# Edge network of a graph kernel: mixing in rows, norm weight on GpSimd; a last sweep with kept one-hots

**Profile.** How to read it: one execution, slowest core, us unless ns; L and a number is a source line. 1 busy time by engine, 2 the same in 40 slices (tenths; PEclk the granted TensorE clock), 3 DMA queues, 4 the chain that set the end, 5 groups by cost and what they waited for, 6 DMA issues and landing times.

```text
span 15485.1 us, 229741 instructions
## 1 busy us (share of the span) xinstructions
PE 11195.4 (72%) x49229; PEld 7523.9 (49%) x49230; DVE 9467.8 (61%) x26798; ACT 6190.5 (40%) x12956; POOL 9302.5 (60%) x9349
## 2 busy tenths in 40 slices
PE   6999996888888888888888887333334555554775
PEld 4777774555555555555555554222223343433554
DVE  4333335888888888888888887333334333334886
ACT  1222223777777777777777775000000111110000
POOL 5666664666666666666666663777776777774000
PEclk9999998888888888889888898555555555555555
DMA  4555554344444444444434342111111222222111
GB/s 149 187 187 187 187 187 148 121 123 121 121 122 122 122 121 122 121 123 122 122 121 123 121 123 70 25 25 25 25 25 33 47 47 46 47 47 51 49 49 40
DMA packets 903508, 1530.65 MB, mean 99 GB/s; under 512 B 190915, under 2 KB 511460, under 8 KB 901797
## 3 DMA queue, kind: packets, MB, share of 16 engines
q1 hardware_dynamic: 590788, 885.95, 17.2%
q0 software_dynamic: 312672, 644.17, 16.8%
HBM read 1134.45 MB, written 394.93 MB: 99 GB/s over the span
## 4 chain that ended last, share of the span: by engine, by line
PE 43%; ACT 17%; POOL 11%; issue 11%; DMA 8%; DVE 6%; DVEq 2%; ACTq 0%; POOLq 0%; SPq 0%
POOL arena L1173 11%; ACT arena L827 10%; PE psum L967 10%; DMA arena<-table,idx_blk 8%; PE psum L1010 6%; PE psum L956 5%; PE psum L1030 5%; PE psum L1019 4%; PE psum L1032 3%; PE psum L1002 3%; PE psum L1043 3%; DVE acc L431 3%; ACT arena L833 2%; PE psum L1106 2%; PE psum L1114 2%
## 5 line engine op out<-in xcount | busy, mean ns | idle before, releaser
L1173 POOL DMA_INDIRECT arena<-table,idx_blk x6464 | 6329.3, 979 | 2268.1 <-issue 1837.2
L431 DVE TENSOR_TENSOR acc<-acc,psum 64x128 f32 (+2 forms) x6464 | 2039.2, 315 | 2371.1 <-PE psum L956 1712.4
L827 ACT ACTIVATE arena<-arena 128x128 f32<-128x128 f32 x6464 | 2621.1, 492 | 12.3 <-DVE arena L642 12.3
L956 PE MATMUL psum<-arena 128*64 128x128 f32 x6464 | 1588.1, 427 | 1348.6 <-DMA arena<-table,idx_blk 1339.9
L956 PEld LDWEIGHTS psum<-arena 128*64 128x64 f32 x6464 | 1266.3, 224 | 1770.6 <-issue 1758.0
L1173 POOL DMA_INDIRECT arena<-table1q,idx_dst x1616 | 1809.2, 1120 | 492.7 <-issue 492.7
L1010 PE MATMUL psum<-arena,wvu 128*128 128x512 f32 x3232 | 1969.6, 696 | 0.0
L1220 POOL TENSOR_TENSOR arena<-arena,mb 128x1024 f32<-128x1024 f32 x404 | 954.1, 2362 | 1684.6 <-DVE arena L650 1684.6
L577 DVE SCALAR_TENSOR_TENSOR arena<-psum,cols,arena 128x512 f32<-128x512 f32 x1616 | 1205.1, 746 | 592.8 <-ACT arena L833 588.3
L967 PE MATMUL psum<-ke,arena 64*128 64x256 f32 x3232 | 1526.8, 651 | 0.4 <-DMA arena<-in_edge_t 0.4
L1002 PE MATMUL psum<-ident,arena 128*128 128x128 f32 x6464 | 1123.9, 301 | 380.8 <-ACT arena L827 380.8
(11 more groups left out here) (170 smaller groups left out, 15351.2 us busy)
## 6 DMA issues: line engine op xcount, KB each, us to landing
kept_keys<-arena SPq DMA_DIRECT2D x404, 512.0 KB, 2.6
arena<-kept_keys SPq DMA_DIRECT2D x404, 512.0 KB, 3.9
arena<-in_edge_t SPq DMA_DIRECT2D x808, 128.0 KB, 3.0
kept_hot<-arena SPq DMA_DIRECT2D x404, 256.0 KB, 3.4
arena<-table,idx_blk POOLq DMA_INDIRECT x6464, 2.5
arena<-kept_hot SPq DMA_DIRECT2D x404, 256.0 KB
kept_rows<-arena SPq DMA_DIRECT2D x404, 132.0 KB, 1.7
arena<-kept_rows SPq DMA_DIRECT2D x404, 132.0 KB, 2.1
```

Of the source, the lines that this page charges most:

```text
L431: V.tensor_tensor(at_, at_, sums, ALU.add).then_inc(added, 1)
L827: A.activation(to, at_, ACT.Identity, bias=shift[z][:, n:n + 1], scale=rstd[z][:, n:n + 1]).then_inc(normed, 1)
L956: last = M.matmul(psum[0:D, z, t * WIN:(t + 1) * WIN], rows[s][:, t, :], onehot[z][:, t, :], start=True, stop=True)
L1173: K.indirect_dma_start(out=dst[:, t, :], out_offset=None, in_=table, in_offset=bass.IndirectOffsetOnAxis(ap=idx[:, t:t + 1], axis=0)).then ...
```

**Timings so far.**

- median of 3 runs: 15473.94 us
- profiled execution: time: 15486.93 us
- profiled execution: span: 15485.1 us
- PE busy: 11195.4 us (72%)
- VectorE (DVE) busy: 9467.8 us (61%)
- ScalarE (ACT) busy: 6190.5 us (40%)
- GpSimd (POOL) busy: 9302.5 us (60%)
- TensorE's mean granted clock: 0.761

**Task.**

```python
def L1(x, src, dst, edge_feature, ...):          # 4 heads, D = O = 64
    for h in range(4):
        K_v, V_v = x @ Kv2v[h], x @ Vv2v[h]
        K_E, V_E = edge_feature @ Ke2v[h], edge_feature @ Ve2v[h]
        q_i = K_v[dst]
        alpha = concatenate([q_i * K_v[src], q_i * K_E], axis=1) * scale
        gate = sigmoid(_ln(alpha, ln_g[h], ln_b[h]))
        m = concatenate([V_v[src], V_E], axis=1)
        m = (m @ Wu[h] + bu[h]) * gate
        m = leaky(_ln(m @ Wm[h] + bm[h], mln_g[h], mln_b[h]))
        heads.append(segment_sum(m, dst))
    ...

def L3(feat, beta, src, dst):
    nh = l2_normalize(feat)
    e = beta[0] * sum(nh[src] * nh[dst], axis=-1)
    p = exp(e - segment_max(e, dst)[dst])
    p = p / segment_sum(p, dst)[dst]
    return segment_sum(feat[src] * p[:, None], dst)

x = layernorm(x + L0(x, ...)); x = layernorm(x + L1(x, ...))
x = layernorm(x + L2(x, ...)); x = layernorm(x + L3(x, ...))
```

**Modification.** In the edge network TensorE takes the gated tile as the stationary operand and the mixing weights as the moving one, so that the mixed values come out with edges on partitions; a fourth product into the same sums adds the centred bias from three bf16 rows. The products of squares with a column of ones, the transposes and two of ScalarE's passes per pair of heads go; ScalarE now squares and copies the rows. VectorE reduces the squares, 65 elements for each of 16 tile-heads, where the last one is a constant. The norm's weight is multiplied in by GpSimd, in a pass ahead of the one that adds the shift. The affine step of a group is counted as two. In the scoring sweep TensorE does the dot products of a group in the same iteration as its transposes, and VectorE scales the scores in the same iteration too. In the weighing sweep one product multiplies the rows of a group with their weights, the unweighted one-hots are read from HBM, and four psum banks are used in place of two. The first table is sent to HBM before the rest of layer 0's preparation. Left out of the diff are the removal of names, a buffer's new place and a count.

```diff
@@ -130,11 +130,11 @@
         vecs = sb("vecs", [D, 6])
         bm_row = sb("bm_row", [1, H, D])
         bm_rest = sb("bm_rest", [1, H, D])
-        bm_cols = sb("bm_cols", [P, 2])
-        mg_cols = sb("mg_cols", [P, 2])
-        bmg_cols = sb("bmg_cols", [P, 2])
-        head_ones = sb("head_ones", [P, 2])
-        eps_o = sb("eps_o", [P, 1])
+        bm_up = sb("bm_up", [1, H, D])
+        bm_part = [sb(f"bm_part{i}", [1, H * D], BF16) for i in range(3)]
+        bm_parts = sb("bm_parts", [3, H * D], BF16)
+        ones3 = sb("ones3", [3, P], BF16)
+        mg = sb("mg", [P, H * D])
         mb = sb("mb", [P, H * D])
         b2 = sb("b2", [P, D])
         beta3 = sb("beta3", [P, 1])
...
@@ -196,11 +195,15 @@
         pen = view(T + 1, [T + 1])
         fwd = view(T, [T])
         seg = view(T, [T])
+        kept_hots = onehot + picked
+        weighted = [fwd[:, s * G * SUM3:(s + 1) * G * SUM3].rearrange("p (t n) -> p t n", t=G) for s in range(U)]
         eq = view(T, [T])
         ends = view(8, [8])
         ids_b = view(2 * P, [2 * P])
         max_b = view(2 * P, [2 * P])
         scr_b = view(2 * P, [2 * P])
+        assert top[0] >= NP + NC * D
+        rows = [view(G * D, [G, D]) for _ in range(U)]
         assert top[0] <= ARENA
 
         top[0] = 2 * G * WIN
@@ -211,13 +214,11 @@
         gate = view(2 * G * P, [2, G * P])
         gm = [view(H * G * P, [H, G, P]) for _ in range(2)]
         o_sb = [view(G * H * D, [G * H, D]) for _ in range(2)]
-        o_fm = [view(G * P, [G, P]) for _ in range(2)]
-        o_sq = [view(G * P, [G, P]) for _ in range(2)]
+        o_sq = [view(G * H * (D + 1), [G * H, D + 1]) for _ in range(2)]
         y = [view(G * H * D, [G * H, D]) for _ in range(2)]
         msg = [view(G * H * D, [G * H, D]) for _ in range(2)]
         st = view(G * H * 6, [G * H, 6])
-        variance = [view(2 * G * H, [2 * G * H]) for _ in range(2)]
-        u = view(2 * G * H, [2 * G * H])
+        var, u = (view(2 * G * H, [2 * G * H]) for _ in range(2))
         d2, sm, m2 = (view(G * H, [G * H]) for _ in range(3))
         rstd = [view(2 * G * H, [2 * G * H]) for _ in range(2)]
         shift = [view(G * H, [G * H]) for _ in range(2)]
...
@@ -479,9 +478,13 @@
             link(V.tensor_reduce(small[0:1, 0:H], bm_row[:, :, :], AX, ALU.add))
             link(V.tensor_scalar(small[0:1, 0:H], small[0:1, 0:H], 1.0 / D, None, ALU.mult))
             link(V.tensor_tensor(bm_rest[:, :, :], bm_row[:, :, :],
-                                 small[0:1, 0:H].unsqueeze(2).to_broadcast([1, H, D]), ALU.subtract), mark="bm_parts")
-            link(V.tensor_scalar(head_ones[:, 1:2], part_f[:, :], float(D), None, ALU.is_ge))
-            link(V.tensor_scalar(head_ones[:, 0:1], part_f[:, :], float(D), None, ALU.is_lt))
+                                 small[0:1, 0:H].unsqueeze(2).to_broadcast([1, H, D]), ALU.subtract))
+            for i in range(3):
+                part = bm_part[i][:, :].rearrange("p (h d) -> p h d", h=H)
+                link(V.tensor_copy(part, bm_rest[:, :, :]), mark="bm_parts")
+                if i < 2:
+                    link(V.tensor_copy(bm_up[:, :, :], part))
+                    link(V.tensor_tensor(bm_rest[:, :, :], bm_rest[:, :, :], bm_up[:, :, :], ALU.subtract))
 
 
             evict("table0", lambda c, ps: V.tensor_tensor(
@@ -535,13 +538,12 @@
                 link(V.tensor_copy(stage[b % 2][:, :, D:ROW1],
                                    node_ps[b % 2][:, 0:BC * H * D].rearrange("p (c n) -> p c n", c=BC)))
                 link(V.tensor_copy(stage[b % 2][:, :, 0:D], xn[:, b * BC:(b + 1) * BC, :]), mark=f"table1{b}")
-            link(V.memset(acc[:, :, :], 0.0))
+            for j in range(64):
+                link(V.memset(acc[:, j // 32, j % 32 * NW // 32:(j % 32 + 1) * NW // 32], 0.0))
             dve.wait_ge(t1_out[0], 32 * 4)
             dve.wait_ge(t1_out[1], 32 * 3)
-            dve.wait_ge(bm_in, 32)
-            link(V.tensor_tensor(bmg_cols[:, :], bm_cols[:, :], mg_cols[:, :], ALU.mult))
             for s in range(2):
-                link(V.memset(variance[s], 1.0), mark="sweep1")
+                link(V.memset(o_sq[s], P * EPS), mark="sweep1")
 
 
 
...
@@ -617,12 +619,13 @@
                     dve.wait_ge(stats1, Q * (i + 1))
                 if now[3]:
                     dve.wait_ge(o_taken, 2 * (i - 2))
-                root, var = rstd[z], variance[z]
+                root = rstd[z]
                 if now[2]:
                     dve.wait_ge(normed, Q * (i - 1))
                 small_step(V.tensor_tensor(d2, st[:, :, 1], st[:, :, 4], ALU.subtract))
                 small_step(V.tensor_tensor(sm, st[:, :, 1], st[:, :, 4], ALU.add))
                 small_step(V.scalar_tensor_tensor(m2, st[:, :, 2], P * EPS1, st[:, :, 5], ALU.add, ALU.add))
+                small_step(V.tensor_reduce(var[:, Q:2 * Q], o_sq[odd], AX, ALU.add))
                 settle()
 
                 small_step(V.scalar_tensor_tensor(d2, d2, P / 4.0, d2, ALU.mult, ALU.mult))
...
@@ -706,19 +709,13 @@
                 dve.wait_ge(a_dots, g + 1)
                 V.tensor_tensor(picked[z], psum[:, 2 + z, :].rearrange("p (t w) -> p t w", t=G), onehot[z],
                                 ALU.mult).then_inc(a_pick, 1)
-                if inside or g >= 1:
-                    after(dve, a_red, g)
-                    scale_score(g - 1, (s - 1) % U)
                 dve.wait_ge(a_pick, g + 1)
                 after(dve, a_score, g - 1)
                 V.tensor_reduce(e_raw[z], picked[z], AX, ALU.add).then_inc(a_red, 1)
-
-            def scale_score(g, s):
+                dve.wait_ge(a_red, g + 1)
                 V.tensor_tensor(score[:, bass.ds(g * G, G)].unsqueeze(2), e_raw[s % 2].unsqueeze(2),
                                 rows3[s][:, :, SUM3:ROW3], ALU.mult).then_inc(a_score, 1)
             steps(dve, score_step, NG, U)
-            dve.wait_ge(a_red, NG)
-            scale_score(NG - 1, U - 1)
             dve.wait_ge(a_score, NG)
             link(V.tensor_scalar(score, score, beta3[:, 0:1], None, ALU.mult), mark="scores")
 
@@ -760,14 +757,17 @@
                              psum[0:SUM3, s, t * WIN:(t + 1) * WIN])
 
             def weigh(g, k, s, inside):
-                after(dve, b_sums, g - 1)
-                for t in range(G):
-                    V.tensor_scalar(onehot[s % 2][:, t, :], iota_f[:, :], rel[:, bass.ds(g * G + t, 1)],
-                                    score[:, bass.ds(g * G + t, 1)], ALU.is_equal, ALU.mult).then_inc(b_hot, 1)
-                if inside or g >= 1:
-                    add3(g - 1, (s + 1) % 2)
+
+                after(dve, b_sums, g - U + 1)
+                dve.wait_ge(b_in[s], 32 * (k + 1))
+                V.tensor_tensor(weighted[s], rows3[s][:, :, 0:SUM3],
+                                score[:, bass.ds(g * G, G)].unsqueeze(2).to_broadcast([P, G, SUM3]),
+                                ALU.mult).then_inc(b_hot, 1)
+                if inside or g >= 2:
+                    add3(g - 2, (s + 2) % U)
             steps(dve, weigh, NG, U)
-            add3(NG - 1, 1)
+            add3(NG - 2, (NG - 2) % U)
+            add3(NG - 1, (NG - 1) % U)
             dve.wait_ge(b_added, T)
 
 
@@ -833,22 +833,12 @@
                     A.activation(gate[:, h % 2, :], psum[:, 2 + h % 2, :], ACT.Sigmoid,
                                  bias=cols[:, 2, h:h + 1], scale=cols[:, 1, h:h + 1]).then_inc(gated, 1)
 
-                def scale_o(j):
-
-                    act.wait_ge(mixed, 2 * (i - 2) + j + 1)
-                    after(act, o_done, 2 * (i - 3) + j + 1)
-                    A.activation(o_fm[j].rearrange("p t n -> p (t n)"), psum[:, 6, :], ACT.Identity,
-                                 bias=bmg_cols[:, j:j + 1], scale=mg_cols[:, j:j + 1])
-                    A.activation(o_sq[j].rearrange("p t n -> p (t n)"), psum[:, 6, :], ACT.Square,
-                                 bias=bm_cols[:, j:j + 1]).then_inc(o_fm_ready, 1)
-
                 def take_o(j):
                     act.wait_ge(o_done, 2 * (i - 2) + j + 1)
-                    part = slice(2 * j * G, 2 * (j + 1) * G)
-                    A.activation(variance[odd][:, G * H + 2 * j * G:G * H + 2 * (j + 1) * G], psum[:, 6, 0:2 * G],
-                                 ACT.Identity, bias=eps_o[:, 0:1], scale=P / D)
-                    A.activation(o_sb[z][:, part, :], psum[:, 0, :].rearrange("p (q d) -> p q d", d=D),
-                                 ACT.Copy).then_inc(o_taken, 1)
+                    pair = slice(2 * j * H, 2 * (j + 1) * H)
+                    ps = psum[:, 6, :].rearrange("p (q d) -> p q d", d=D)
+                    A.activation(o_sq[z][:, pair, 0:D], ps, ACT.Square, scale=(P / D) ** 0.5)
+                    A.activation(o_sb[z][:, pair, :], ps, ACT.Copy).then_inc(o_taken, 1)
 
                 if now[1]:
                     norm(i - 1, (s + 3) % U, odd, 1)
@@ -859,26 +849,20 @@
                     after(act, m_done, H * (i - 3))
```

(100 more changed lines are left out.)

**Estimate beforehand.** The prediction took VectorE to bound the edge network, the gathers the scoring sweep and TensorE the last sweep. Its terms gave 15474 - 140 - 280 - 20 = 15034 us, stated as 15030 us, range 14880 to 15220.

**After the run.** Faster: a run takes 3.3% less time than it did.

The changed kernel takes 14955.68 us, the median of 8 runs (14952.21 to 14960.99), against 15473.57 us for the kernel before in the same comparison: a ratio of 0.9665, 95% interval 0.9655 to 0.9676, so 518 us less. The prediction said 15030 us, range 14880 to 15220. The sum came out near; its terms did not.

A forecast was written before the change was run, and what follows sets the result against it.

The forecast's parts named there:

- the scoring sweep: Scoring stage between edge network and last sweep: held by the gathers, so no change in time.
- The edge network: Edge stage: VectorE becomes the sole limit at 16.8 us per group, 0.35 us less, about 140 us over 404 groups.
- the wait for ScalarE before the gates: Edge network: VectorE's 1.46 us wait per group for ScalarE's sigmoid was expected to go.
- 1.24 us for the squares: Edge network: VectorE sums 1040 squares per partition, adding about 1.24 us per group.
- GpSimd's second pass: Edge network: another 2.36 us pass on GpSimd fits, since GpSimd waits 4.1 us per group for its input.
- VectorE's small waits: Edge network: about 0.9 us of small waits per group stay on VectorE.
- The weighing sweep: Last sweep: TensorE sets about 2.0 to 2.1 us per group, from 2.77 us, saving about 280 us over 404 groups.
- The reads of the kept one-hots: Last sweep, part of the slower case (about 15650 us, chance 0.05): one-hot reads hold its gain to 200 us.
- The early table: Kernel start: sending the first table early saves some 20 us.

**Why the total was right and its terms were not.**

**The main cause of the outcome: the scoring sweep, which the prediction said would not change.** It took 259 us less (2334.7 to 2075.6 us), half of the 518 us. The prediction said that the gathers hold that sweep and left it there; it did not ask what ends GpSimd's gaps between them. The gather of a group may start only when VectorE has scaled the scores of the group four before, because the scaling reads the same slot. Before the change both the dot products and the scaling ran one iteration late, so that scaling waited for the rows of two groups later to land; GpSimd stood still until then, and a group took 5.79 us. With only these two steps put back in the changed kernel it took 15219.39 us, 264 us more, and 86 of the 92 gathers before which GpSimd idled more than 1 us (of 691 in 1000 us) started 0.78 to 0.84 us after a scaling ended. With either step alone put back it took 14902.36 and 14930.96 us, none of the 264. One late step is hidden by the four slots, two are not: the round trip from one group's rows to the gather that it releases and on to that gather's rows took 11.48 us, which is more than two groups of 5.1 us and less than three. Left to itself GpSimd needs four gathers of about 0.98 us with 0.3 us between them, about 5.1 us, which is what it now takes. This failed as a step of the argument, not as a size.

**The edge network: the mechanism was right, the gain was put too high.** The prediction said that the wait for ScalarE before the gates would go, that VectorE would pay 1.24 us for the squares and set the pace, and that GpSimd's second pass would fit: 16.8 us per group and 140 us less. The wait went from 170.0 to 0.3 us in 2000 us, the sum takes 1.22 us, and the stage takes 16.95 us per group, 85 us less. The mis-sized term is VectorE's small waits: the prediction kept 0.9 us of them without a reason, where its own rows leave 2.5 - 1.46 = 1.04 us, and the trace after has 412 us in 6400, 1.09 us per group. VectorE is the limit, but only just: with the sum of squares left out the kernel took 14888.25 us, 67 us less and not the 493 us that 1.22 us in each of 404 groups would be, because GpSimd is then full at 16.8 us. With GpSimd's weight pass left out instead it took 14948.83 us, 7 us less and within the intervals, so that pass costs next to nothing today.

**GpSimd's load was more than its two passes.** The prediction asked only whether the second pass of 2.36 us fits into a wait of 4.1 us. But the gathers became longer with that pass in: 1216 and 1117 ns each, and 1088 and 957 ns with the pass left out, although nothing about the gathers differs. Per group of eight that is 4 x 0.128 + 4 x 0.160 = 1.15 us on top of the pass's 2.36 us. The trace shows where it comes from. With the pass in, GpSimd's order of work falls so that one gather of each group starts inside VectorE's product of rows, a pass of 2.28 us with two inputs in SBUF; with the pass left out none does. All 118 such gathers between 5000 and 7000 us end 0.82 to 0.83 us after the product, and so take 2.03 us in place of 0.95 us: 1.08 of the 1.15 us. Gathers that start inside VectorE's reduction of squares, which has one input, take 0.95 us (118 of them). The Trainium skill, GPSIMD Engine Reference, section 8 (Key points), states that GpSimd shares its SBUF interfaces with VectorE and contends with VectorE instructions that have two SBUF inputs. The trace agrees, with these numbers.

**The weighing sweep: the limit was named wrongly.** The prediction had TensorE set 2.0 to 2.1 us per group and a gain of 280 us. It took 2.30 us per group, 186 us less. TensorE was not the limit: its products took 1.5 us per group (65.8 us for 43 to 44 groups) at a granted clock of 0.75, where they had taken 1.97 us at 0.50 before, and it waited for VectorE. VectorE's stream is 1.13 us of adds, 0.43 us of product and 0.76 us of gaps, in part register reads for the adds' offsets. It had set the pace before the change too: 1.12 us of one-hots, 1.13 us of adds and 0.53 us of gaps (116.7 + 16.9 us idle for 253 groups) are the 2.77 us of a group. So the gain is 0.69 us of busy time less 0.23 us of new gaps, 0.46 us; the prediction counted only busy time, and put the product at 0.35 us. With the product left out a group still took 2.10 us (14869.99 us in all), with TensorE waiting 179.7 of 500 us for VectorE's adds. The reads of the kept one-hots were not the limit either: without the product the rate rose from 172 to 189 GB/s.

**The early table gave nothing.** The prediction put 20 us on it, from no row. The first message pass starts 3.2 us later than before. In the chain of the changed kernel from 125 to 162 us (start, duration, what) the reason for the small gain at the start stands in the last line:

```profile
130.38 0.33 SPq L1239
...
130.76 13.68 DMA acc<-dinv_flat
```

This is the broadcast of the nodes' degree factors, which the next step on VectorE needs. Before, SyncE issued it at 108.76 us and it had landed, after 10.0 us, before it was needed. Now it comes behind the table in SyncE's order, so it is issued at 130.76 us, when the table is complete, and 13.68 us of it stand in the chain. VectorE starts to add the first group at 163.47 us against 167.87 us before, 4.4 us earlier in place of 20. What the start gained is lost again ahead of the edge network, where VectorE clears the accumulator. The diff cuts that memset into 64, and the timelines show its price, before and after:

```profile
2549.15 10.72 DVE L538 MEMSET acc<- 128x12800 f32 x1 [2.73 <-issue]
...
2543.08 21.23 DVE L542 MEMSET acc<- 128x200 f32 x64
```

VectorE came to it 6.1 us earlier and left it 4.4 us later.

**Why the sum fitted.** Predicted: 140 + 280 + 20 = 440 us. Measured in the profiled executions: 85 + 186 + 259 us less and 15 us more in the rest, 516 us. Two terms fell short by 149 us together, one did not come, and one of 259 us had not been seen. That the sum came out near was luck. A range that holds the result says little about the reasons.

**What to carry to other kernels.**

Follow every engine that looks like the limit back to what ends its gaps: in a ring of slots, count how many groups lie between filling a slot and the last reader's release, and remember that each step run "one iteration late" takes one off. Where an engine handles many short instructions with register offsets, count its stream from start to start, not its busy time. When two engines are within one per cent of each other, relieving one of them is worth only that per cent. When a trace gives one instruction very different durations, look at what another engine was doing at the moment it started.

**What had not been expected of the hardware.**

- A gather instruction on GpSimd that starts while VectorE is in a long pass with two inputs in SBUF ends only 0.8 us or more after that pass; those that start in the pass's first 0.04 us are not lengthened. Every gather above 1.1 us in the edge network from 5000 to 7000 us (235 of 943) started inside the product of rows or the message pass and ended 0.82 to 1.05 us after it. Every one above 1.0 us in the scoring sweep (162 of 689 from 12600 to 13600 us in the kernel before, 92 of 778 in the changed one) started inside a one-hot's pass and ended 0.81 to 0.85 us after it. The others took 0.94 to 1.03 us. Where two schedules differ only in when VectorE's passes fall, that was worth most of 53 us (the scoring sweep with the scaling alone put back).
- TensorE's granted clock in the weighing sweep was 0.50 with TensorE busy 71% of the time and products of 426 ns; after the change it was 0.75 with TensorE busy 67% and a mean of 350 ns, and 0.86 with 64% and 322 ns in the run without the product of rows and weights. The clock has two levels, 1.2 and 2.4 GHz: 0.50 is the lower one all the time, and 0.75 is each of them half of the time. A higher busy share did not go with a higher clock here. Why the clock rose was not tried.
- 64 memsets of 200 elements per partition took 21.2 us where one of 12800 elements took 10.7 us: each is busy 225 ns, and the next starts 333 ns after it started.
- A broadcast that had been hidden became 13.68 us of the chain when a 1.6 MB store, which had to wait for its data, was put ahead of it in the same engine's order.
